# First batch of a graph aggregation: three column chunks open instead of two, node sums and row tiles placed anew

**Profile.** How to read it: one execution, slowest core, us unless ns; L and a number is a source line. 1 busy time by engine, 2 the same in 40 slices (tenths; PEclk the granted TensorE clock), 3 DMA queues, 4 the chain that set the end, 5 groups by cost and what they waited for, 6 DMA issues and landing times.

```text
span 2360.9 us, 32372 instructions
## 1 busy us (share of the span) xinstructions
PE 2276.1 (96%) x11094; PEld 1918.6 (81%) x11094; DVE 1909.3 (81%) x2906; ACT 1610.5 (68%) x2624; POOL 1097.2 (46%) x814
## 2 busy tenths in 40 slices
PE   1799999999999999999999999999999999999997
PEld 1688888888888888888888888877888888888886
DVE  4677878877778777788687787667999999999998
ACT  5567557657746756756756854467888888888884
POOL 1242423433334334243243243346767667676764
PEclk8899999999999999999999999999999999999999
DMA  9669868868957966965975971111222212121222
GB/s 202 147 153 219 187 146 206 202 144 187 229 126 184 231 141 161 233 163 141 238 168 135 231 167 43 61 65 45 73 62 63 72 55 81 54 81 54 75 60 54
DMA packets 170661, 315.19 MB, mean 134 GB/s; under 512 B 30464, under 2 KB 81152, under 8 KB 163328
## 3 DMA queue, kind: packets, MB, share of 16 engines
q1 hardware_dynamic: 165888, 296.34, 53.0%
q10 hardware_dynamic: 4608, 16.78, 1.9%
HBM read 262.68 MB, written 50.33 MB: 133 GB/s over the span
## 4 chain that ended last, share of the span: by engine, by line
PE 91%; DVE 2%; DMA 2%; ACT 2%; POOL 1%; SPq 1%; issue 1%; POOLq 0%; DVEq 0%; ACTq 0%
PE bank L1070 38%; PE bank L1080 19%; PE bank L1524 9%; PE bank L1505 5%; PE bank L1526 5%; PE bank L1507 5%; PE bank L1506 5%; PE bank L1039 3%; PE bank L1045 1%; PE bank L1487 1%; PE bank L1477 1%; DMA sum_rows<-adj 1%; SPq L401 1%; DMA x_rows<-adj 1%; POOL sum_sq L1305 1%
## 5 line engine op out<-in xcount | busy, mean ns | idle before, releaser
L1070 PE MATMUL bank<-unit_hi,feat 128*128 128x512 f32 x4096 | 1021.5, 392 | 21.0 <-ACT unit_hi L575 16.5
L1070 PEld LDWEIGHTS bank<-unit_hi,feat 128*128 128x128 f32 x4096 | 769.8, 189 | 181.4 <-ACT unit_hi L575 17.5
L575 ACT CAST unit_hi<-at 128x1024 fp32r<-128x1024 f32 x512 | 535.1, 1048 | 393.0 <-PE bank L1080 392.1
L817 DVE TENSOR_TENSOR unit_lo<-at,unit_hi 128x1024 fp32r<-128x1024 f32 x368 | 483.1, 1322 | 231.3 <-ACT unit_hi L575 229.7
L715 POOL TENSOR_TENSOR unit_lo<-at,unit_hi 128x1024 fp32r<-128x1024 f32 x144 | 356.1, 2473 | 671.0 <-ACT unit_hi L575 671.0
L1080 PE MATMUL bank<-unit_lo,feat 128*128 128x512 f32 x2048 | 549.3, 390 | 0.4 <-POOL unit_lo L715 0.4
L1080 PEld LDWEIGHTS bank<-unit_lo,feat 128*128 128x128 f32 x2048 | 385.9, 188 | 81.5 <-POOL unit_lo L715 0.8
L1524 PE MATMUL bank<-w2s,s_hi 128*128 128x512 f32 x960 | 340.1, 398 | 0.0
L1305 POOL TENSOR_TENSOR sum_sq<-sum_sq,sq 128x512 f32<-128x512 f32 x224 | 295.1, 1317 | 75.9 <-ACT sq L1257 32.3
L1526 PE MATMUL bank<-w2s,s_lo 128*128 128x256 f32 x960 | 269.5, 281 | 0.0
L1268 ACT ACTIVATE hid<-bank,b_sb 128x512 f32<-128x512 f32 x256 | 176.1, 688 | 82.6 <-PE bank L1507 81.2
(11 more groups left out here) (103 smaller groups left out, 2704.9 us busy)
## 6 DMA issues: line engine op xcount, KB each, us to landing
sum_rows<-adj SPq DMA_DIRECT2D x404, 256.0 KB, 5.1
x_rows<-adj SPq DMA_DIRECT2D x152, 256.0 KB, 7.3
third<-adj SPq DMA_DIRECT2D x148, 256.0 KB, 6.5
feat_x<-x SPq DMA_DIRECT2D x256, 64.0 KB, 4.5
third<-x SPq DMA_DIRECT2D x512, 32.0 KB, 3.5
x_scratch<-x SPq DMA_DIRECT2D x32, 512.0 KB, 6.3
agg_scratch<-agg_rows ACTq DMA_DIRECT2D x32, 512.0 KB, 6.7
agg_raw<-agg_scratch SPq DMA_DIRECT2D x32, 512.0 KB, 3.7
```

Of the source, the lines that this page charges most:

```text
L575: act.copy(ring_view(unit_hi, b, c, u), at_unit(b, c, u)).then_inc(hi_ready, 1)
L817: dve.tensor_tensor(ring_view(unit_lo, b, c, u), at_unit(b, c, u), ring_view(unit_hi, b, c, u).bitcast(F32), ALU.subtract).then_inc(dve_lo, 1)
L1070: pe.matmul(outs[ob], feat[:, t, part_of, ob * P:(ob + 1) * P], hi[:, tt, :], start=(t == 0 and part_of == 0), stop=False)
```

**Old kernel.**

| what | value |
| --- | --- |
| median of 3 runs | 2361.85 us (2361.62 to 2362.75) |
| the profiled execution | 2362.82 us, its span 2360.9 us |
| TensorE busy | 2276.1 us (96%) |
| VectorE, ScalarE, GpSimd busy | 81%, 68%, 46% |
| chain that ended last | TensorE 91% |
| TensorE busy from 0 to 120 us | 59.6 us |
| TensorE busy from 120 to 140, 140 to 160, 160 to 180 us | 17.60, 20.00, 20.00 us |
| TensorE's interval from unit to unit, at 137 us; eight matmuls of one high part there | 2.72 us; 1.98 us |
| a unit's high part cast and its low part subtracted, ScalarE and VectorE at 137 us | 1.05 us, 1.19 us |
| second aggregate, from its cast on ScalarE to its low part done on VectorE, at 123 us | 2.4 us |
| node sums waiting for their load (ScalarE) | 10.2 us in 4 waits, longest 6.5 us |

**Task.**

```python
def _L0_gnn_ref(x, adj, weight, bias):
    d_inv_sqrt = (jnp.sum(adj, axis=-1) + 1e-05) ** (-0.5)
    adj_norm = d_inv_sqrt[..., :, None] * adj * d_inv_sqrt[..., None, :]
    support = jnp.einsum('bni,io->bno', x, weight)
    return jnp.einsum('bnm,bmo->bno', adj_norm, support) + bias
...
def _L1_gnn_ref(x, adjacency, epsilon, W1, b1, rms_weight, W2, b2):
    neighbor_sum = jnp.einsum('bnm,bmd->bnd', adjacency, x)
    agg = epsilon * x + neighbor_sum
    h = jnp.einsum('bnd,dh->bnh', agg, W1) + b1
    h = jax.nn.silu(_rmsnorm(h, rms_weight))
    return jnp.einsum('bnh,hd->bnd', h, W2) + b2
...
x = _layernorm(x + _L0_gnn_ref(x, adj, L0_gnn_weight, L0_gnn_bias), axis=-1)
x = _layernorm(x + _L1_gnn_ref(x, adj, ...), axis=-1)
```

**Change tried.** The first batch opens three chunks before the last row group is needed: six units of the third chunk come ahead of the last two pairs of each chunk, so 18 units instead of 12 lie ahead of the regular loop. The third chunk sums in two more PSUM banks, and the first three weight products share the last two banks, two tiles in each. The places of everything that hangs on the order (casts of the aggregates, weight products, bias, sums, normalisation, stores, late transpositions) are listed anew for the first batch. The next batch's node sums stand three units apart up to the sixth chunk, and row tiles 1, 2 and 3 of the next batch are loaded in another order.

```diff
 FIRST_ORDER = ((0, 0), (0, 1), (0, 2), (0, 3), (1, 0), (1, 1), (1, 2), (1, 3), (0, 4), (0, 5), (1, 4), (1, 5),
-               (0, 6), (0, 7), (1, 6), (1, 7))
-FIRST_NODE_LOAD_AT = {**NODE_LOAD_AT, (1, 7): [], (2, 1): [9], (2, 3): [], (2, 4): [10], (2, 6): [], (2, 7): [11]}
-FIRST_NODE_SUM_AT = {**NODE_SUM_AT, (1, 7): [], (2, 1): [8], (2, 3): [], (2, 4): [9], (2, 6): [], (2, 7): [10]}
-FIRST_LATE_T_AT = {(1, 5): [15], (1, 7): [14]}
+               (2, 0), (2, 1), (2, 2), (2, 3), (2, 4), (2, 5), (0, 6), (0, 7), (1, 6), (1, 7), (2, 6), (2, 7))
+FIRST_NODE_LOAD_AT = {(2, 2): [8], (2, 5): [9], (3, 0): [10], (3, 3): [11], (3, 6): [12], (4, 1): [13], (4, 4): [14],
+                      (4, 7): [15]}
+FIRST_NODE_SUM_AT = {(2, 5): [8], (3, 0): [9], (3, 3): [10], (3, 6): [11], (4, 1): [12], (4, 4): [13], (4, 7): [14],
+                     (5, 2): [15]}
+FIRST_LATE_T_AT = {(2, 2): [15], (2, 5): [14]}
+FIRST_ROWS_AT = {**ROWS_AT, (5, 0): [], (5, 1): [2], (5, 2): [1, 3]}
+FIRST_T_AT = {**T_AT, (5, 4): [], (5, 6): [1], (5, 7): [2]}
+FIRST_PART_AT = {**PART_AT, (5, 4): [], (5, 6): [1], (5, 7): [2]}
+FIRST_BIAS_AT = {(2, 5): [0, 1], (2, 6): [2, 3], (3, 1): [4, 5], (3, 2): [6, 7], (3, 4): [8, 9], (3, 5): [10, 11]}
+FIRST_SCALE_AT = {(2, 7): [0, 1], (3, 0): [2, 3], (3, 2): [4, 5], (3, 3): [6, 7], (3, 5): [8, 9], (3, 6): [10, 11]}
+FIRST_NORM_AT = {(3, 1): [0], (3, 4): [1], (3, 7): [2]}
+FIRST_STORE_AT = {(3, 2): [0], (3, 5): [1], (4, 0): [2]}
+FIRST_AGG_AT = {(2, 6): 0, (3, 0): 1, (3, 2): 2}
+FIRST_W_AT = {(2, 6): 0, (3, 1): 1, (3, 4): 2}
+FIRST_EPS_AT = {(2, 6): [0], (3, 3): [1], (5, 2): [2], (5, 5): [3]}
+FIRST_DONE = (20, 22, 24)
 EPS_AT = {(2, 3): [0], (3, 3): [1], (5, 2): [2], (5, 5): [3]}
...
-        agg_ps = [[psum[2 * s + ob] for ob in range(DK)] for s in range(2)]
+        agg_banks = [[psum[2 * s + ob] for ob in range(DK)] for s in range(3)]
...
-        EARLY = LU // NJ + UPC // 2
+        EARLY = 18
...
-            return FIRST_ORDER[c * UPC + u] if b == 0 and c < 2 else (c, u)
+            return FIRST_ORDER[c * UPC + u] if b == 0 and c < 3 else (c, u)
+        def agg_ps(b, c):
+            return agg_banks[2 if (b, c) == (0, 2) else c % 2]
+        def y_tile(b, j, i):
+            return psum[6 + i // 2][:, i % 2 * D:(i % 2 + 1) * D] if b == 0 and j < 3 else y_ps[i][:, 0:D]
+        def agg_at(b, c, u):
+            if b == 0 and c <= 3:
+                return FIRST_AGG_AT.get((c, u))
+            return c - 1 if u == 2 else None
+        def w_at(b, c, u):
+            if b == 0 and c <= 3:
+                return FIRST_W_AT.get((c, u))
+            return c - 1 if 1 <= c <= NJ and u == (1 if c == NJ else 2) else None
...
-            if b == 0 and c in (1, 2) and (c, u) < (2, 4):
-                return {(2, 1): [0, 1], (2, 2): [2, 3]}.get((c, u), [])
+            if b == 0 and c <= 3:
+                return FIRST_SCALE_AT.get((c, u), [])
...
-                        for k in ROWS_AT.get((c, u), []):
+                        for k in (ROWS_AT if b else FIRST_ROWS_AT).get((c, u), []):
                             load_later(b, k)
...
-                act.wait_ge(unit_free, b * UNITS + (UPC * (c + 1) if b or c else 2 * UPC - 2) + RING)
+                act.wait_ge(unit_free, b * UNITS + (FIRST_DONE[c] if b == 0 and c < 3 else UPC * (c + 1)) + RING)
...
             slots(8, 9)
             sum_tiles(12)
-            slots(10)
+            slots(10, 11)
             sum_tiles(14)
-            slots(11)
+            slots(12, 13)
             sum_tiles(15)
+            slots(14, 15)
             split_group(3)
+            slots(16, 17)
...
-                        if u == (2 if b or c > 1 else 6):
-                            split_agg(b, c - 1)
+                        if agg_at(b, c, u) is not None:
+                            split_agg(b, agg_at(b, c, u))
...
             invert_group(2)
-            slots(8, 12)
+            slots(8, 15)
             invert_group(3)
+            slots(15, 18)
...
             slots(8, 9)
             transpose_tiles(12)
-            slots(10)
+            slots(10, 11)
             transpose_tiles(13)
-            slots(11)
+            slots(12, 13, 14)
             find_group(3)
+            slots(15)
             split_group(3)
+            slots(16, 17)
...
-                    dve.wait_ge(y_ready, b * NT + t + 1)
-                    dve.scalar_tensor_tensor(x1_t, y_ps[t % TPC][:, 0:D], dinv[:, t:t + 1], x_in[:, t % XS, :],
+                    dve.wait_ge(y_ready, t // 2 * 2 + 2 if b == 0 and t < 3 * TPC else b * NT + t + 1)
+                    dve.scalar_tensor_tensor(x1_t, y_tile(b, t // TPC, t % TPC), dinv[:, t:t + 1], x_in[:, t % XS, :],
                                              op0=ALU.mult, op1=ALU.add).then_inc(summed, 1)
                     dve.wait_ge(summed, b * NT + t + 2)
...
-                        for j in EPS_AT.get((c, u), []):
+                        for j in (EPS_AT if b else FIRST_EPS_AT).get((c, u), []):
                             add_eps(j)
-                        if u == (2 if b or c > 1 else 6):
-                            split_agg(b, c - 1)
+                        if agg_at(b, c, u) is not None:
+                            split_agg(b, agg_at(b, c, u))
...
                     if j == 0:
                         pe.wait_ge(deg_ready, NJ)
                     pe.wait_ge(summed, b * NT + TPC * j + 1)
+                    if b == 0 and j < 3:
+                        pe.wait_ge(agg_lo, b * CPB + j + 3)
                     for i in range(TPC):
                         cols = slice(i * P, (i + 1) * P)
                         for k in range(DK):
                             for s in range(2):
-                                pe.matmul(y_ps[i][:, 0:D], agg[:, 0, k, cols], w0s[:, k, s, :],
+                                pe.matmul(y_tile(b, j, i), agg[:, 0, k, cols], w0s[:, k, s, :],
                                           start=(k == 0 and s == 0), stop=False)
+                        if b == 0 and j < 3:
+                            add_low(j, i)
+                    if b == 0 and j < 3:
+                        return
                     pe.wait_ge(agg_lo, b * CPB + j + 3)
                     for i in range(TPC):
-                        cols = slice(i * P, (i + 1) * P)
-                        for k in range(DK):
-                            last = pe.matmul(y_ps[i][:, 0:D], agg[:, 1, k, cols], w0s[:, k, 0, :],
-                                             start=False, stop=(k == DK - 1))
-                        last.then_inc(y_ready, 1)
+                        add_low(j, i)
+                def add_low(j, i):
+                    cols = slice(i * P, (i + 1) * P)
+                    for k in range(DK):
+                        last = pe.matmul(y_tile(b, j, i), agg[:, 1, k, cols], w0s[:, k, 0, :],
+                                         start=False, stop=(k == DK - 1))
+                    last.then_inc(y_ready, 1)
                 for c in range(CPB):
                     for u in range(UPC):
-                        if b == 0 and (c, u) in ((0, 0), (0, 2), (1, 0), (1, 4)):
-                            fold_group(((0, 0), (0, 2), (1, 0), (1, 4)).index((c, u)))
-                        if u == (7 if b == 0 and c == 1 else 1 if c == NJ else 2) and 1 <= c <= NJ:
-                            times_w(c - 1)
+                        if b == 0 and (c, u) in ((0, 0), (0, 2), (1, 0), (1, 7)):
+                            fold_group(((0, 0), (0, 2), (1, 0), (1, 7)).index((c, u)))
+                        if w_at(b, c, u) is not None:
+                            times_w(w_at(b, c, u))
                         if (c, u) == FOLD_AT and not is_last:
                             pe.wait_ge(*later_sums(b + 1, PART_TILES - 1))
                             fold_sums(PART_TILES)
                         chunk, pair = unit_of(b, c, u)
-                        if pair == 0:
+                        if pair == 0 and (b, chunk) != (0, 2):
                             pe.wait_ge(agg_lo, b * CPB + chunk + 1)
                         pe.wait_ge(hi_ready, b * UNITS + c * UPC + u + 1)
                         if chunk % NJ == 0:
                             pe.wait_ge(feat_lo, b * 2 * NT + chunk // NJ * NT + UT * (pair + 1))
                         hi, lo = ring_view(unit_hi, b, c, u), ring_view(unit_lo, b, c, u)
-                        outs = [agg_ps[chunk % 2][ob][:, :] for ob in range(DK)]
+                        outs = [agg_ps(b, chunk)[ob][:, :] for ob in range(DK)]
```

More of the change, by code:

```diff
@@ L350, in scaled_at, with biased_at @@
             return []
-        def biased_at(c, u):
+        def biased_at(b, c, u):
+            if b == 0 and c <= 3:
+                return FIRST_BIAS_AT.get((c, u), [])
             if c == NJ:
@@ L362, in normalised_at @@
         def normalised_at(b, c, u):
-            if b == 0 and c == 2:
-                return [0] if u == 3 else []
+            if b == 0 and (c, u) < (4, 1):
+                return FIRST_NORM_AT.get((c, u), [])
```

(20 more changed lines are left out.)

**Estimate beforehand.** The prediction took TensorE to bound the kernel, its matmuls being the chain of waits from about 132 us. From 2361.85 us, less 2 net won, plus 3.5 for crowded VectorE, it came near 2363.5 us, range 2356 to 2368.5.

**After the run.** About level: a run takes 0.39% more time than it did.

The changed kernel took 2371.13 us (median of 7 runs, 2370.8 to 2373.49), the kernel before 2362.33 us (7 runs beside it, 2361.62 to 2363.5). The ratio is 1.0039, with a 95% interval of 1.0028 to 1.0049: slower by 8.8 us. The profiled execution took 2373.49 us, its span is 2371.7 us, against 2360.9 us before. TensorE's busy time rose by 2.9 us (2279.0 us after, 2276.1 us before), so about 8 of the 10.8 us that came in are waiting. This profiled execution is the slowest of the seven, 2.4 us above their median.

A forecast was written before the change was run, and what follows sets the result against it.

The forecast's parts named there:

- The main cause: Before the first weight product: ScalarE waits for the late first node load, opening a new TensorE pause of about 8 us.
- the slow restarts: Slow matmuls behind pauses before about 132 us: two of three (3.69 and 3.09 us, against 1.98) go, 2.8 us won.
- about 10 us of wins: TensorE's pauses before about 132 us shrink or go, with two slow restarts: 2.7 + 2.1 + 2.4 + 2.8 us.
- 8 us of loss: Before the first weight product: 16.4 us from a unit's end to the aggregate's parts, while TensorE has 8.2 us of units.
- net 2 us won: Before the fourth chunk: about 10 us of wins against the new pause of about 8 us with a slow restart.
- The pause for the last degrees: In the third chunk: one unit (2.72 us) fills part of the 4.52 us pause, leaving about 1.8 us.
- the crowded VectorE: One unit of the fourth chunk: sums, diagonal's epsilon and feature splits make its low part 2 to 5 us late; 3.5 charged.
- The step that failed: From about 132 us on: the chain of waits is TensorE's matmuls, one unit every 2.72 us.
- the forecast's best case: Whole kernel: 2352 us is in reach should the first node load not hold ScalarE.

**Why the prediction was wrong.**

The forecast was 2363.5 us, no change that matters, in a range of 2356 to 2368.5; the measured time was 2371.13 us, clearly slower.

**The main cause, which the forecast had.** The change puts the last of the first batch's row transpositions (row tile 14) at the very unit at which ScalarE sums the first of the next batch's node tiles that are loaded for their sums. That load waits for the transposition, ScalarE waits 10.89 us for the load, and the cast of the first aggregate stands behind the sum in ScalarE's order. TensorE pauses 8.25 us before the first weight product; the forecast said about 8. With the slow matmuls behind it, TensorE loses 10.8 us there, where the kernel before lost 4.1 us. That this is the main cause is shown, not argued: with that one transposition moved three units earlier, the kernel took 2363.8 us, a ratio of 0.9997 to the kernel before against 1.0039, and the pause fell to 0.87 us (in that run the smaller losses below were still there). With the transposition left late and only the sum moved behind the aggregate's cast, the pause was gone as well, and the time was 2365.5 us. The aggregate's last unit was done near 122.4 us and its cast came at 133.57 us. The Trainium skill's page "TensorE: Matmul & The Clock Gate" gives ScalarE a strict first-in, first-out queue in the table at its head; the trace agrees, by these 11 us.

**A term that was mis-sized: the slow restarts.** A slow restart is the stretch behind a pause in which the matmuls run at a lower clock. The forecast had about 10 us of wins against 8 us of loss, net 2 us won, and let two of three slow restarts go. The pause for the last degrees shrank from 4.52 to 2.34 us (forecast 1.8), but its slow restart stayed in the profiled execution: 4.44 us from unit to unit behind it instead of 2.72. The restart behind the long pause cost 2.4 us where the forecast took the 1.6 us of the old one: the first weight product took 5.26 us, against 2.83 at full clock. Counted as TensorE's time from the start of one unit to the start of the next, over the steady 2.72 us, the changed kernel loses 4.7 us at the last degrees and 10.8 us before the first weight product; the kernel before lost 14.5 us at its three pauses. So this part came out 1.0 us worse than before, not 2 us better.

**A term that was right: the crowded VectorE.** The forecast charged 3.5 us (2 to 5) at one unit of the fourth chunk, whose low part would come late; the trace has 3.7 us over four units there, with a longest wait of 2.15 us for one low part. It was not taken away in any run, so its cause is read from the trace alone: ahead of that low part VectorE has the diagonal at 157.06 us, then two of the current batch's node tiles to add up, with their statistics, and a feature split.

**The step that failed: the sum ended there.** The forecast followed the waits to the fourth chunk and took TensorE to run without a pause from then on, as before. The change also moves the last of the next batch's node sums into the sixth chunk, where it ends at 210.68 us. The next batch's row tile 1 shares its buffer, so that its load can only be issued at 211.07 us and lands at 221.72 us; ScalarE waits 5.40 us for it, and TensorE loses 3.8 us. Another 1.5 us goes at the fourth weight product, since the cast of the fourth aggregate stands in ScalarE's order behind the sum of the next batch's node tile 12, which waits 3.18 us for its load. That is 5.3 us that the forecast did not have. The first part was tested: with the late transpositions moved ahead, among the first 18 units, the kernel took 2362.74 us; with, in addition, the sums one step earlier and the rows in their old order it took 2358.98 us, and the pause in the sixth chunk was gone. The second part is read from the trace. The same gap shows in the forecast's best case, 2352 us should the node load not hold ScalarE: with the transpositions moved ahead it held ScalarE no longer, and the kernel was 0.8 us below the kernel before, within the noise, not 10 us: the losses at the fourth and sixth chunks were still there, and 2352 us leaves out the forecast's own 3.5 us for the fourth.

Together: 1.0 + 3.7 + 5.3 = 10.0 us by the two timelines, where the forecast had 1.5 (3.5 of crowding less the 2 us won). The two spans differ by 10.8 us, the medians by 8.8: the profiled execution of the changed kernel was the slowest of its seven, 2.4 us above their median, and which of the terms are smaller in the others is not shown.

**What the third open chunk is worth.** With it kept, the transpositions moved ahead and the sums placed earlier, the kernel was 4.5 us (2.4 to 6.6) faster than the kernel before, so the idea was not what made it slower. How much of this gain is the third chunk's is open: the same places were not tried with two chunks open.

**What to carry to other kernels.**

Where work is listed by unit, an entry only says when an engine gets to it: when a load starts, follow its semaphore back to the last instruction that it waits for, and see that the consumer stands behind that by the load's whole way (about 7 us here, 10.7 us for the row tile that was issued behind another), not behind the place where the load is listed. Whoever puts a waiting instruction into an engine's order holds up everything behind it, so what TensorE needs next (here the aggregate's cast) goes ahead of it. And when a chain of loads through one buffer is pushed later, follow it to its last link: the cost may show up a hundred microseconds on, in the next user of that buffer.

**What the runs showed of the hardware.**

The same pause does not always cost the same. Behind 2.34 us of idle TensorE the changed kernel's granted clock was 0.72 on average in the next 6 us, between the two levels of 1.2 and 2.4 GHz, and the first unit took 1.7 us too long. With the late transpositions moved ahead the pause at the same place was 2.35 us, and the granted clock stayed at 1.00: no slow matmul behind it. All five kernels with three open chunks had this pause, with TensorE busy for 4.56 or 4.57 us of the 7 us from 103 to 110 us and without a pause from 90 to 103 us. The granted clock behind it was 0.72 to 0.74 in three of them and 1.00 in two. One of these two, in which only the first node sum stands later, does the same work as the changed kernel up to there. In columns: stretch, its length, busy us of each engine with instructions, granted clock, DMA share, GB/s; first the changed kernel, then the one with the late transpositions moved ahead.

```profile
110.00:116.00 6.00, 6.00 (x21) 4.75 (x20) 5.28 (x4) 2.48 (x3) 0.63 (x1) 0.72 0.01 3
...
136.00:142.00 6.00, 5.91 (x27) 5.85 (x28) 3.80 (x10) 0.90 (x2) 0.00 (x0) 0.55 0.59 126
```

```profile
110.00:116.00 6.00, 6.00 (x28) 4.96 (x27) 3.13 (x3) 3.12 (x4) 2.16 (x1) 1.00 0.01 3
```

The second line is the restart behind the 8.25 us pause: 0.55, nearly the low level throughout, and 2.4 us lost in the weight product behind it. The page "TensorE: Matmul & The Clock Gate" of the Trainium skill, in its part 1, says that the number of slow matmuls at the start of one and the same kernel varies from run to run. These runs show the like behind a pause in the middle of a kernel, 1.7 us of restart in one execution and none in another, though each kernel was profiled once. A restart behind a pause of this size is thus a term to be given as 0 to 1.7 us, not as a fixed price.
